# A new order at the start of a transformer layer: both halves of x first, then the conditioning

**Trace summary.** The page is one execution under the profiler, slowest core; times in us unless marked ns, Lnnn a source line. Parts: engine busy times, 40 slices in busy tenths (PEclk is TensorE's granted clock), DMA queues, the critical chain, the costliest instruction groups (busy, mean ns, idle before and its releaser), DMA issues.

```text
span 410.2 us, 5836 instructions; the slowest of 8 cores (405.6 to 410.2 us)
## 1 busy us (share of the span) xinstructions
PE 390.2 (95%) x1960; PEld 291.2 (71%) x1960; DVE 243.3 (59%) x461; ACT 241.4 (59%) x527; POOL 141.8 (35%) x144
## 2 busy tenths in 40 slices
PE   1989979989999999999999999999999999999996
PEld 1568568645687657676554888888888888888885
DVE  3698978997988888878889574662301311111013
ACT  1355868898999999899976384574442122222220
POOL 3133975563779185830654400030314000000000
PEclk9999989998999999999999999999999999999999
DMA  7997555343251525264634580000000110000002
GB/s 204 304 298 241 146 138 118 82 112 83 62 123 41 141 66 119 50 136 130 185 127 141 194 245 12 0 0 2 1 2 0 42 62 0 0 2 0 0 2 103
DMA packets 21290, 38.08 MB, mean 93 GB/s; under 512 B 3960, under 2 KB 7546, under 8 KB 20428
## 3 DMA queue, kind: packets, MB, share of 16 engines
q1 hardware_dynamic: 18060, 31.41, 28.8%
q10 hardware_dynamic: 3200, 6.29, 4.7%
HBM read 23.50 MB, written 2.17 MB: 63 GB/s over the span
## 4 chain that ended last, share of the span: by engine, by line
PE 84%; DVE 6%; DMA 3%; issue 2%; POOL 1%; SPq 1%; ACT 1%; ACTq 0%; DVEq 0%; POOLq 0%
PE banks L970 21%; PE banks L977 21%; PE banks L380 9%; PE banks L456 7%; PE banks L472 6%; PE banks L487 6%; PE banks L404 5%; PE banks L392 5%; DMA x_res<-in_x 2%; DVE h_b L1586 1%; DVE h_t_lo L1404 1%; DMA q_stack<-q_stack 1%; PE banks L357 1%; PE banks L507 1%; POOL h_t_lo L1932 1%
## 5 line engine op out<-in xcount | busy, mean ns | idle before, releaser
L1474 DVE TENSOR_REDUCE neg_max<-banks 128x1 f32<-128x512 f32 x128 | 83.6, 682 | 17.4 <-PE banks L456 16.5
L1829 DVE TENSOR_TENSOR act_t_lo<-act,act_t_hi 128x512 fp32r<-128x512 f32 x32 | 22.6, 705 | 113.8 <-ACT act_t_hi L1319 113.8
L1065 ACT ACTIVATE banks<-banks,neg_max 128x512 f32<-128x512 f32 x128 | 85.2, 668 | 6.3 <-DVE neg_max L1474 5.8
L1058 ACT ACTIVATE probs<-banks 128x512 f32<-128x512 f32 x128 | 71.1, 601 | 14.4 <-PE banks L472 12.2
L1311 ACT ACTIVATE act<-banks,vecs 128x512 f32<-128x512 f32 x32 | 22.0, 688 | 97.7 <-PE banks L970 93.1
L456 PE MATMUL banks<-k_stack,q_stack 97*128 97x512 f32 x128 | 49.4, 417 | 3.4 <-issue 2.4
L970 PE MATMUL banks<-h_t_hi,w_hi 128*128 128x512 f32 x128 | 50.3, 393 | 0.5 <-POOL h_t_lo L1932 0.5
L970 PE MATMUL banks<-h_t_hi,w_lo 128*128 128x512 f32 x128 | 49.9, 390 | 0.0
L970 PE MATMUL banks<-h_t_lo,w_hi 128*128 128x512 f32 x128 | 49.8, 389 | 0.0
L977 PE MATMUL banks<-w_hi,act_t_lo 128*128 128x512 f32 x128 | 49.8, 389 | 0.0
L977 PE MATMUL banks<-w_hi,act_t_hi 128*128 128x512 f32 x128 | 49.8, 389 | 0.0
(11 more groups left out here) (147 smaller groups left out, 708.5 us busy)
## 6 DMA issues: line engine op xcount, KB each, us to landing
ada<-in_ada_w SPq DMA_DIRECT2D x4, 1024.0 KB, 11.2
w<-in_ff_w ACTq DMA_DIRECT2D x4, 1024.0 KB, 6.8
o<-recip_scratch SPq DMA_DIRECT2D x32, 64.0 KB, 2.1
w<-in_ff_w SPq DMA_DIRECT2D x2, 1024.0 KB, 8.5
out<-x_res SPq DMA_DIRECT2D x8, 256.0 KB, 2.1
q_stack<-part_hi SPq DMA_DIRECT2D x28, 64.0 KB, 2.0
k_stack<-part_hi SPq DMA_DIRECT2D x28, 64.0 KB, 2.0
q_stack<-q_stack SPq DMA_DIRECT2D x7, 256.0 KB, 3.1
```

The costliest lines, as they stand in the source:

```text
L1058: nc.scalar.activation(probs(u, s)[:, hh, :], second_bank(u, i)[0][:], ACT.Exp).then_inc(exp_done, 1)
L1065: nc.scalar.activation(first[i % 3][:], first[i % 3][:], ACT.Exp, bias=neg_max[:, half, i:i + 1], accum_out=sums[:, half, i:i + 1]).then_i ...
L1474: nc.vector.tensor_reduce(neg_max[:, half, i:i + 1], first[i % 3][:], AX_X, ALU.max, negate=True).then_inc(max_done, 1)
L1829: nc.vector.tensor_tensor(act_t[1][:, j % RING, :], act32[:, j % 2, :], f32(act_t[0][:, j % RING, :]), ALU.subtract).then_inc(act_lo_done, 1)
```

**Old kernel.**

| | before |
| --- | --- |
| median of 3 runs | 413.52 us (412.05 to 457.78) |
| span of the profiled execution, slowest core | 410.2 us (cores: 405.6 to 410.2) |
| TensorE busy | 390.2 us (95%) |
| VectorE busy | 243.3 us (59%) |
| ScalarE busy | 241.4 us (59%) |
| GpSimd busy | 141.8 us (35%) |
| granted clock of the cores, mean | 0.992 to 1.000 |

**Task.**

```
h = ada_norm(x, cond, ln1, ada1)            # layer norm * (1 + scale) + shift, scale and shift from cond @ w
q, k, v = h @ wq + bq, h @ wk + bk, h @ wv + bv
q, k = rotary(q), rotary(k)                  # 16 heads of 32
x = x + softmax(q @ k.T / sqrt(32)) @ v @ wo + bo
h = ada_norm(x, cond, ln2, ada2)
x = x + gelu(h @ ff_w1 + ff_b1) @ ff_w2 + ff_b2
```

**Change tried.**

- SyncE loads both halves of x first (the second half ahead of the first in the queue), then both halves of the first conditioning weight, then wq and wk; sin, cos, the mask rows, the second conditioning weight and wo come later. On the host, x is laid out so that each partition's part of a load is contiguous.
- ScalarE makes the rounded input of chunks 1 to 3 itself from PSUM (`high_start`); before, VectorE cast it from the float32 copy. VectorE only makes the low part (`low_start`).
- In the first projections, the two products with the high weights run first, and those with the low weights last (`project_high`, `project_low`).
- TensorE's filler products (`warm`) run on a memset tile at the very start and on the identity; those between the steps of conditioning are gone.
- The lists of steps of all engines, for the start and the four units of attention, have a new order. The MLP's are the same.

```diff
-        QK_BANK = ((0, 1, 0, 1), (0, 1, 0, 0), (0, 0, 1, 0), (1, 1, 0, 1))
+        QK_BANK = ((0, 1, 7, 1), (0, 1, 0, 0), (0, 0, 1, 0), (1, 1, 0, 1))
...
+            def project_high(j, c):
+
+                name, col = "wq" if j % 2 == 0 else "wk", (j // 2) * P
+                pe.wait_ge(w_hi_done, weight_turn(name, 0))
+                for p, h in enumerate(h_t):
+                    pe.wait_ge((h_hi_done, h_lo_done)[p], c + 1)
+                    nc.tensor.matmul(qk_bank(0, j)[:], W[name][0][:, c, col:col + P], h[:, c, :], start=(c == p == 0), stop=False)
+
+            def project_low(j):
+
+                name, col = "wq" if j % 2 == 0 else "wk", (j // 2) * P
+                pe.wait_ge(w_lo_done, weight_turn(name, 0))
+                for c in range(KC):
+                    last = nc.tensor.matmul(qk_bank(0, j)[:], W[name][1][:, c, col:col + P], h_t[0][:, c, :], start=False, stop=(c == KC - 1))
+                last.then_inc(qk_done, 1)
...
             def warm(count):
 
-                pe.wait_ge(ident_in, 16)
-                pe.wait_ge(ada_in[0][0], 16)
+                pe.wait_ge(warm_set, 1)
                 for _ in range(count):
-                    nc.tensor.matmul(dense[0], ident[:], ada[0][:, 0, 0, :], start=True, stop=True)
+                    nc.tensor.matmul(dense[0][:, 0:HALF], h32_start[:, 0, 0:P], h32_start[:, 0, 0:HALF], start=True, stop=True)
...
             def start():
+                warm(6)
+                warm(1)
                 transpose_start(0)
+                warm_ident(4)
                 transpose_start(1)
                 conditioned(0, 0)
-                warm(1)
                 transpose_conditioned(0, 0)
                 transpose_start(2)
-                warm(1)
                 transpose_start(3)
-                warm(1)
-                warm(1)
                 conditioned(0, 1)
                 transpose_conditioned(0, 1)
-                warm(1)
-                warm(1)
-                project(0, 0, 0, 0, range(0, 1))
-                project(0, 0, 1, 0, range(0, 1))
-                project(0, 0, 0, 0, range(1, 2))
-                project(0, 0, 1, 0, range(1, 2))
-                project(0, 0, 0, 0, range(2, 4))
-                project(0, 0, 1, 0, range(2, 4))
-                pe.wait_ge(raw_done, 1)
-                project(0, 0, 2, 0, range(0, 1))
+                project_high(0, 0)
+                project_high(0, 1)
+                project_high(0, 2)
+                project_high(1, 0)
+                project_high(1, 1)
+                project_high(1, 2)
+                project_high(0, 3)
+                project_low(0)
+                project_high(1, 3)
+                project_low(1)
+                project_high(2, 0)
+                project_high(2, 1)
...
+            def high_start(c):
+
+                act.wait_ge(h_hi_done, c)
+                if c % 2 == 0:
+                    act.wait_ge(norm_ready, c // 2 + 1)
+                nc.scalar.activation(h_t[0][:, c, :].rearrange("p (t n) -> p t n", t=TT),
+                                     banks[:, START_BANK:START_BANK + TT, c * P:(c + 1) * P], ACT.Identity,
+                                     scale=gain[0][:, c, 0:1], bias=shift[0][:, c, 0:1]).then_inc(h_hi_done, 1)
...
             def start():
                 copy_conditioned(0, 0)
-                weight_half_hi('wq', 0)
                 norm_start(0)
                 norm_start(1)
+                high_start(1)
                 copy_conditioned(0, 1)
+                weight_half_hi('wq', 0)
+                high_start(2)
+                norm_start(2)
                 weight_half_hi('wk', 0)
-                norm_start(2)
+                high_start(3)
                 norm_start(3)
                 weight_half_hi('wv', 0)
...
             def start():
+                load_first(2)
                 load(vecs, 'vecs', vecs_in)
+                load_first(0)
                 load(ident, 'ident', ident_in)
+                load_ada(0, 0)
+                load_ada(0, 1)
                 load(mask8, 'mask', mask_in)
-                load_first(0)
-                load_ada(0, 0)
-                load_first(2)
                 load_half('wq', 0)
-                load_ada(0, 1)
-                put_mask()
                 load_half('wk', 0)
```

More of the change, by code:

```diff
@@ L520, in transpose_norm2, with warm_ident @@
                 last.then_inc(tr2_done, 1)
+            def warm_ident(count):
+                pe.wait_ge(ident_in, 16)
+                for _ in range(count):
+                    nc.tensor.matmul(dense[0][:, 0:P], ident[:], ident[:], start=True, stop=True)
             def start():
+                warm(6)
+                warm(1)
                 transpose_start(0)
+                warm_ident(4)
                 transpose_start(1)
                 conditioned(0, 0)
-                warm(1)
@@ new lines, in start @@
+                project_high(0, 3)
[4 more added lines that the diff above has]
+                project_high(2, 1)
+                values(0, 0, 0, 0, range(0, 1))
+                pe.wait_ge(raw_done, 2)
+                project(0, 0, 3, 0, range(0, 2))
+                project_high(2, 2)
+                project(0, 0, 3, 0, range(2, 3))
+                project_high(2, 3)
+                gather(0, 0)
@@ L560, in start @@
[L560 to L563, removed]
+                first_scores(0, 0, 0, 1)
+                values(0, 0, 0, 0, range(2, 3))
+                first_scores(0, 0, 2)
+                conditioned(1, 0)
                 first_scores(0, 0, 3)
                 pe.wait_ge(raw_done, 3)
-                conditioned(1, 0)
-                first_scores(0, 0, 4)
@@ L568, in start @@
-                values(0, 0, 2, 0, range(2, 3))
+                values(0, 0, 2, 0, range(0, 1))
+                values(0, 0, 0, 0, range(3, 4))
+                values(0, 0, 1, 0, range(0, 3))
+                first_scores(0, 0, 4, 5)
                 conditioned(1, 1)
-                first_scores(0, 0, 5, 6)
+                first_scores(0, 0, 6, 7)
+                values(0, 0, 1, 0, range(3, 4))
+                values(0, 0, 2, 0, range(1, 2))
+                first_scores(0, 0, 8)
+                values(0, 0, 2, 0, range(2, 4))
@@ L571, in start @@
+                first_scores(0, 0, 9)
+                values(0, 0, 3, 0, range(0, 2))
+                first_scores(0, 0, 10)
                 pe.wait_ge(raw_done, 4)
                 transpose_norm(1, 0)
[L573 to L578, removed]
+                first_scores(0, 0, 11)
@@ L579, in start @@
                 pe.wait_ge(ada_copied, 3)
[L580 to L583, removed]
+                project(1, 1, 0, 0, range(0, 2))
+                first_scores(0, 0, 12)
+                project(1, 1, 0, 0, range(2, 3))
+                first_scores(0, 0, 13, 14)
                 project(1, 1, 0, 0, range(3, 4))
+                values(0, 0, 3, 0, range(2, 3))
@@ L594, in start @@
[L594 to L597, removed]
+                first_scores(0, 0, 16, 17)
                 pe.wait_ge(max_lo_done, 1)
                 values(1, 1, 1, 0, range(0, 1))
+                first_scores(0, 0, 18)
+                pe.wait_ge(raw_done, 6)
+                values(1, 1, 0, 0, range(0, 1))
+                values(1, 1, 1, 0, range(1, 2))
+                values(1, 1, 0, 0, range(1, 2))
@@ L601, in unit_0 @@
+                first_scores(0, 0, 19)
             def unit_0():
+                values(1, 1, 0, 0, range(2, 3))
+                values(1, 1, 1, 0, range(2, 3))
                 second_scores(0, 0, 0, (0,))
[L603 to L607, removed]
+                values(1, 1, 0, 0, range(3, 4))
+                values(1, 1, 1, 0, range(3, 4))
@@ L687, in unit_0 @@
-                project(2, 0, 1, 1, range(1, 2))
+                project(2, 0, 1, 1, range(0, 2))
                 first_scores(1, 1, 18)
-                project(2, 0, 1, 1, range(2, 4))
-                second_scores(0, 0, 7, (2, 3))
+                second_scores(0, 0, 7, (1, 2))
+                project(2, 0, 1, 1, range(2, 3))
                 first_scores(1, 1, 19)
+                project(2, 0, 1, 1, range(3, 4))
+                second_scores(0, 0, 7, (3,))
                 pe.wait_ge(max_lo_done, 3)
@@ L693, in unit_0 @@
                 values(2, 0, 0, 1, range(0, 1))
+                second_scores(1, 1, 0, (0,))
                 first_scores(1, 1, 20)
-                values(2, 0, 0, 1, range(1, 3))
+                values(2, 0, 0, 1, range(1, 2))
                 first_scores(1, 1, 21)
             def unit_1():
-                second_scores(1, 1, 0, (0,))
+                second_scores(1, 1, 0, (1,))
+                first_scores(1, 1, 22)
                 probs_v(0, 0, 3)
-                first_scores(1, 1, 22)
@@ L702, in unit_1 @@
-                second_scores(1, 1, 0, (1,))
+                pe.wait_ge(raw_done, 10)
+                values(2, 0, 1, 1, range(0, 1))
                 first_scores(1, 1, 23)
```

(206 more changed lines are left out.)

718 lines of the change are left out of this document (348 added, 370 removed).

**Effect.** The edit cost 1.3% of the run time.

The changed kernel takes 418.69 us (median of 4 runs, 417.35 to 430.44) against 413.12 us of the kernel before in the same comparison: the ratio is 1.013, with a 95% interval from 1.0094 to 1.0167. It is 1.3% slower; neither the direction nor the size of the forecast held, and 418.69 us lies outside its range of 403.5 to 414.5 us.

What follows compares the result with a forecast made beforehand. The prediction took TensorE to bound the kernel, at 84% of the chain of waits. It summed -3 - 1.5 + 0.5 = -4.0 us to 409.5 us, with a range of 403.5 to 414.5 us.

Steps and rivals of the forecast that it cites:

- Their loss may cost some clock, about 0.5 us: At the start, removing the six warming products between the transposes was to cost about 0.5 us through a lower TensorE clock.
- The six warming products overlap with waits: Between the transposes at the start, the six removed TensorE filler products were said to run during waits.
- 3 us earlier for the start of the projections: At the start, reordered loads, ScalarE making the rounded input and low-weight products run last were to start projections 3 us earlier.
- This should stay to the end: The 3 us gained at the projections' start was to last to the kernel's end, as TensorE is nearly full afterwards.
- The new orders may save 1.5 us: In the attention between 50 and 100 us, new orders might save 1.5 us of 4.6 us idle in stalls.
- The way to the other side: Half clock while TensorE waits for parameters, plus three or four new stalls like 50 to 60 us: about 420 us.

**Why the prediction was wrong.**

The forecast was 409.5 us, 4.0 us less than before, as the sum of 3 us from an earlier start, 1.5 us from stalls that the new orders would save, and 0.5 us lost to the clock. Measured were 418.69 us against 413.12, 1.3% more (0.94 to 1.67%).

- **The main cause** is two losses of about 3 us each on TensorE's path. The first projections ran at half clock: all 8 cores are granted 1.2 GHz for 3.4 or 6.8 us from about 22 us on, and the stretch from the first projection to the first score tile took 18.7 instead of 15.9 us. With seven useless products added, four before the first transposes and three in TensorE's waits, the clock stays at 2.4 GHz there, the stretch takes 16.7 us, the first score tile starts 3.5 us earlier and the kernel takes 413.99 us, a ratio to the kernel before of 1.0053 instead of 1.013. And a 1 MB weight load issued 15 us later than before met the loads that bring back the reciprocals of the last softmax sums, which took 6.6 us to land instead of 2.0, so that TensorE waited 1.0 to 3.9 us before the last output projection; with that one load put back the kernel took 415.46 us, a ratio of 1.0063, and six of the eight cores no longer waited. With both mended it took 411.64 us, a ratio of 0.997 (0.9928 to 1.0012).
- **"Their loss may cost some clock, about 0.5 us"** is the term that was mis-sized most. The stretch at half clock took 2.8 us more, and 2.0 us of them went when fillers kept the clock up; the other 0.8 us are open. The step that failed: the fillers were priced by the waits that they fill, not by the work that runs at half speed once they are gone.
- **"The six warming products overlap with waits"** was also wrong of the old order: taken out of the kernel before, they let the projections begin 2.2 us earlier. They stood on the path, and paid for themselves: the half clock came on seven of eight cores, and the end stayed at 408.1 us in the one profiled execution.
- **"3 us earlier for the start of the projections"** was twice what came: 1.6 us (22.4 to 20.8 us). The second conditioning did move up, as the queue's order said. Its products start at 17.4 instead of 19.4 us. But the first half of x was there later: its first statistics start about 1.1 us later than the 7.0 us of before (medians of 8 cores). That its load now shares the DMA engines with the second half is the likely reason; it was argued, not tried. With the seven fillers added the projections began 3.1 us earlier than before (19.3 us). The kernel before had no fillers ahead of its first conditioning either, so the 1.5 us gained by the added ones are no part of what the forecast counted on, and that 3.1 us is near its 3 us is luck.
- **"This should stay to the end"** held of the start alone, not of the whole. Whatever a kernel of these had gained or lost at the first score tile it still had at the last second-pass tile, within 1 us: +1.2 and +1.6 us in the changed kernel, -2.5 and -2.5 us with both losses mended. The loss behind that tile was not foreseen.
- **"The new orders may save 1.5 us"** between 50 and 100 us came true there and not in the whole. TensorE's idle time in that window fell from 4.5 to 3.3 us (medians of 8 cores), and a stretch at half clock, which six cores had between 59 and 98 us before, is left on one. But from 100 to 150 us the idle time rose from 0.0 to 1.0 us, and from the first score tile to the last second-pass tile it took 182.0 us before and with both losses mended, and 182.4 us in the changed kernel. So the new orders also lose something elsewhere in the attention; where was not tried.
- **What the sum left out altogether** is the end of the last attention unit. The diff moved one `load_w1(1)` behind all exponentials and the copy of the last reciprocals behind eight other steps of VectorE (221.5 instead of 214.8 us); both lead to the last output projection. The way to the other side had named both kinds of loss, the half clock in the waits and stalls by the new orders, and put them at 420 us; but it looked for the stalls in the attention as at 50 to 60 us and not at this joint, and the forecast gave all outcomes slower by over 2% a chance of 6% and named none for this way. The measured 1.3% falls within the 2% that had 0.78.

**What to carry to other kernels.**

When a change takes filler products away or makes the waits of TensorE longer, count what the next few microseconds of real work cost at half clock before anything else: here 2 to 3 us for some 16 products. In a diff that reorders whole instruction lists, look first at the start and at the joint between two stages, where the two losses lay here, and check for each large load what small load on the path it will now meet. Put large loads where no small one is awaited: the 1 MB load here cost the kernel 0.7% where it met the four small ones.

**What the runs showed of the hardware.**

- On the slowest core of the changed kernel TensorE idled for 0.4, 1.4 and 0.6 us between 16.1 and 21.1 us, with short transposes and 32-column products between, and was granted 1.2 GHz from 22.6 us on; all eight cores fell, between 21.2 and 24.3 us. With fillers in these waits, and four more before the transposes, it kept 2.4 GHz there on all eight.
- The recorded clock can be silent on the start. In the kernel before it reads 1.00 from 0 us on, but on all eight cores the 32 products of the first conditioning took 1.94 us, at 11 to 12 us, and those of the second 1.08 us, at 19 to 20 us. The same 32 products took up to 1.94 us in the changed kernel, where the record reads 0.50. So the first ones of the kernel before most likely ran at the lower clock, though no record says so.
- Four 64 KB loads on one queue took 4.2 to 6.8 us to land with a 1 MB load issued 0.14 us earlier on another queue (slowest core of the changed kernel), and 3.1 to 3.6 us in the same order with that load issued 13 us ahead of them (slowest core; medians of the eight cores 1.9 to 3.4 us). Before the change they took 1.9 to 2.1 us.
